# The delta rule's U by small transfers during its chain, and the inner norm in two VectorE passes

## The edit

SyncE no longer stores U to DRAM and loads it back behind the chain. At every step of the chain it sends the new chunk from SBUF to SBUF, one transfer of 16 rows of 512 bytes for each sequence, 64 in all, counted apart for the even and the odd tiles. GpSimd weighs the even tiles by kappa, VectorE the odd ones. The static product's tiles are ordered as even in one bank and odd in the other. The inner norm is two scalar_tensor_tensor operations for each tile, all on VectorE, and GpSimd's part of it is gone. `dve_gates` now stands behind the inner norm.

```diff
@@ -220,11 +219,9 @@
         ch_us = sem("chain_u_sb")
         ch_s = sem("chain_s_ps")
         ch_ss = sem("chain_s_sb")
-        u_out = [sem("u_out0"), sem("u_out1")]
-        u_in = [sem("u_in0"), sem("u_in1")]
+        u_in = [sem("u_in_even"), sem("u_in_odd")]
+        U_IN = 16 * NB * NJ // 2
         vn_ps = sem("vn_ps")
-        in_stats = sem("inner_stats")
-        in_pool = sem("inner_norm_pool")
 
         N_LAGS = C - 1
         n_of = [NJ * NB // 2 * (C - d) for d in range(1, C)]
@@ -273,18 +270,15 @@
             e.dma_start(fsc[:, :, :], w["hidden_scales"].rearrange("p (i k) -> p i k", i=4)).then_inc(ld_ffn, 16)
             e.dma_start(fs3[:, :], w["w3_s"].partition_broadcast(P)).then_inc(ld_ffn, 16)
 
-            e.wait_ge(ch_us, NJ)
-            for b in range(NB):
-                e.dma_start(u_scr[b].rearrange("(j t) d -> t j d", t=C),
-                            Uall[32 * b:32 * b + C, :, :]).then_inc(u_out[b // 2], 16)
-            for h in range(2):
-                e.wait_ge(u_out[h], 32)
-                e.dma_start(aN[:, 4 * h:4 * h + 4, :],
-                            u_scr[2 * h:2 * h + 2].rearrange("b (n p) d -> p (b n) d", p=P)).then_inc(u_in[h], 16)
+            for j in range(NJ):
+                f, row = divmod(j * C, P)
+                e.wait_ge(ch_us, j + 1)
+                for b in range(NB):
+                    e.dma_start(aN[row:row + C, 2 * b + f, :], Uall[32 * b:32 * b + C, j, :]).then_inc(u_in[f], 16)
             e.wait_ge(fs_ok, 1)
             e.wait_ge(fs_late, 1)
-            e.wait_ge(u_in[0], 16)
-            e.wait_ge(u_in[1], 16)
+            e.wait_ge(u_in[0], U_IN)
+            e.wait_ge(u_in[1], U_IN)
             e.dma_start(fh1[:, :, :], w["h1T"].rearrange("(k p) f -> p k f", p=P)).then_inc(ld_ffn, 16)
             e.dma_start(fh2[:, :, :], w["h2T"].rearrange("(k p) f -> p k f", p=P)).then_inc(ld_ffn, 16)
             for f in phases["sync"]:
@@ -427,6 +421,9 @@
             e.tensor_scalar(kap[:, :], kap[:, :], sc[:, 10:11], 1.0, ALU.mult, ALU.add).then_inc(kap_ok, 1)
             e.wait_ge(ld_g0, 32)
             e.tensor_tensor(bN[:, :, :], xN[:, :, :], g0[:, 1:2, :].broadcast_to([P, NT, D]), ALU.add).then_inc(kap_ok, 1)
+            e.wait_ge(kap_ok, 6)
+            e.wait_ge(u_in[0], U_IN)
+            by_kappa(e, 0).then_inc(kap_ok, 1)
 
         def act_delta(e):
             e.wait_ge(ld_k, 16)
@@ -584,59 +581,43 @@
                 m.then_inc(ch_s, 1)
             e.wait_ge(ch_us, NJ)
             for n in range(NT):
-                m = e.matmul(ps[:, n // 4, (n % 4) * P:(n % 4 + 1) * P], kT[:, n * P:(n + 1) * P], W0[:, :],
+                m = e.matmul(ps[:, n % 2, (n // 2) * P:(n // 2 + 1) * P], kT[:, n * P:(n + 1) * P], W0[:, :],
                              start=True, stop=True)
             m.then_inc(vn_ps, 1)
             EARLY["pe_gates"](e)
 
+        def by_kappa(e, f):
+
+            a8 = aN[:, f:NT:2, :].rearrange("p n (h k) -> p n h k", k=DH)
+            k8 = kap[:, :].rearrange("p (n h) -> p n h", n=NT)[:, f:NT:2, :]
+            return e.tensor_tensor(a8, a8, k8.unsqueeze(3).broadcast_to([P, NT // 2, 16, DH]), ALU.mult)
+
         def dve_delta_out(e):
 
-            e.wait_ge(kap_ok, 6)
-            EARLY["dve_gates"](e)
+            e.wait_ge(ld_g0, 32)
             e.wait_ge(vn_ps, 1)
-            for h in range(2):
-                q = slice(4 * h, 4 * h + 4)
-                e.wait_ge(u_in[h], 16)
-                a8 = aN[:, q, :].rearrange("p n (h k) -> p (n h) k", k=DH)
-                done(e.tensor_tensor(a8, a8, kap[:, 64 * h:64 * h + 64].unsqueeze(2).broadcast_to([P, NT * 8, DH]), ALU.mult))
-                done(e.scalar_tensor_tensor(zN[:, q, :], ps[:, h, :].rearrange("p (n d) -> p n d", d=D), 2.0, aN[:, q, :],
+            for f in range(HALVES):
+                q = slice(f, NT, 2)
+                e.wait_ge(u_in[f], U_IN)
+                if f == 0:
+                    e.wait_ge(kap_ok, 7)
+                else:
+                    done(by_kappa(e, f))
+                done(e.scalar_tensor_tensor(zN[:, q, :], ps[:, f, :].rearrange("p (n d) -> p n d", d=D), 2.0, aN[:, q, :],
                                             ALU.mult, ALU.subtract))
-                for n in range(4 * h, 4 * h + 4):
+                for n in range(f, NT, 2):
                     done(e.bn_stats(stats[:, n, :], zN[:, n, :]), wait=(n == NT - 1))
             norm_stats(zN, True, 0, NT)
-            e.nop().then_inc(in_stats, 1)
-            inner_norm(e, 0, N_IN, done)
-            for n in range(N_IN):
-                done(e.bn_stats(stats[:, n, :], zN[:, n, :]), wait=False)
-            e.wait_ge(in_pool, NT - N_IN + 2)
-            for n in range(N_IN, NT):
-                done(e.bn_stats(stats[:, n, :], zN[:, n, :]), wait=(n == NT - 1))
-            layer_norm(zN, xN, ln_out, stats_taken=True)
-
-        N_IN = 6
-
-        def inner_norm(e, first, last, step):
-
-            e.wait_ge(ld_g0, 32)
-            for n in range(first, last):
-                step(e.tensor_scalar(aN[:, n, :], zN[:, n, :], mv[:, n, 0:1], rs_y[:, n:n + 1], ALU.subtract, ALU.mult),
-                     n == last - 1)
-            q = slice(first, last)
-            step(e.tensor_tensor(aN[:, q, :], aN[:, q, :], g0[:, 0:1, :].broadcast_to([P, last - first, D]), ALU.mult))
-            step(e.tensor_tensor(zN[:, q, :], aN[:, q, :], bN[:, q, :], ALU.add))
-
-        def pool_inner_norm(e):
-            e.wait_ge(in_stats, 1)
-            count = [0]
-
-            def step(i, wait=True):
-                count[0] += 1
-                i.then_inc(in_pool, 1)
-                if wait:
-                    e.wait_ge(in_pool, count[0])
-            inner_norm(e, N_IN, NT, step)
-
-        phases = {"sync": [], "pool": [pool_delta, pool_inner_norm], "act": [act_delta], "dve": [dve_delta, dve_delta_out], "pe": [pe_delta]}
+            for n in range(NT):
+                done(e.scalar_tensor_tensor(aN[:, n, :], zN[:, n, :], mv[:, n, 0:1], g0[:, 0, :], ALU.subtract, ALU.mult),
+                     wait=(n == NT - 1))
+            for n in range(NT):
+                done(e.scalar_tensor_tensor(zN[:, n, :], aN[:, n, :], rs_y[:, n:n + 1], bN[:, n, :], ALU.mult, ALU.add),
+                     wait=(n == NT - 1))
+            EARLY["dve_gates"](e)
+            layer_norm(zN, xN, ln_out)
+
+        phases = {"sync": [], "pool": [pool_delta], "act": [act_delta], "dve": [dve_delta, dve_delta_out], "pe": [pe_delta]}
 
         EARLY = {}
```

More of the change, by code:

```diff
@@ L172, in decoder @@
         y_tok = nc.dram_tensor("y_tok", [T, D], F32, kind="Internal").ap()
-        u_scr = nc.dram_tensor("u_scr", [NB, S, D], F32, kind="Internal").ap()
         k_scr = nc.dram_tensor("k_scr", [NB, 3, AD, AH * S], BF16, kind="Internal").ap()
```

## What the kernel has to compute

```python
x_act = tanh(x)                              # q = k = x_act
static_out = einsum('bld,ed->ble', x_act, W) # v
def step(S, (k_t, v_t, q_t)):                # for every head, d = 8
    S = lam * S
    u = beta * (v_t - S.T @ k_t)
    S = S + outer(k_t, u)
    return S, S.T @ q_t
y = static_out + o_dyn
attn = (y - mean(y)) * rsqrt(var(y) + 1e-5) * ln_gamma + ln_beta
x = layernorm(x + attn)
...                                          # five more parts
```

## The kernel as it stood

| | before |
|---|---|
| time, median of 3 runs (range) | 501.92 us (500.13 to 503.52) |
| profiled execution: its own time, span | 498.08 us, 496.3 us |
| TensorE busy, share of the span | 320.4 us, 65% |
| VectorE busy | 266.7 us, 54% |
| ScalarE busy | 157.0 us, 32% |
| GpSimd busy | 106.7 us, 21% |
| chain that ended last, by engine | PE 53%, DVE 26%, DMA 7%, issue 5% |

### One profiled run, no edit

The page is one execution under the profiler, slowest core; times in us unless marked ns, Lnnn a source line. Parts: engine busy times, 40 slices in busy tenths (PEclk is TensorE's granted clock), DMA queues, the critical chain, the costliest instruction groups (busy, mean ns, idle before and its releaser), DMA issues.

```text
span 496.3 us, 7543 instructions
## 1 busy us (share of the span) xinstructions
PE 320.4 (65%) x2807; PEld 206.1 (42%) x2807; DVE 266.7 (54%) x862; ACT 157.0 (32%) x274; POOL 106.7 (21%) x135
## 2 busy tenths in 40 slices
PE   2920366604697080795299937389878849999992
PEld 1520244503585050684167726115434334444462
DVE  3599544196568951362678866397865073100005
ACT  4895111002353011352030061205646714321110
POOL 1079992030000007677200000700000000000000
PEclk9965555655599556699589967657999988999997
DMA  8999100450000201610100032430300000000001
GB/s 154 247 194 230 30 4 4 73 183 0 1 2 0 74 1 43 181 32 9 44 0 2 1 55 40 53 46 1 62 8 3 0 2 1 0 1 0 0 1 42
DMA packets 33540, 22.62 MB, mean 46 GB/s; under 512 B 6151, under 2 KB 31119, under 8 KB 33312
## 3 DMA queue, kind: packets, MB, share of 16 engines
q1 hardware_dynamic: 32576, 21.07, 20.0%
q0 software_dynamic: 928, 1.06, 0.7%
HBM read 16.17 MB, written 5.13 MB: 43 GB/s over the span
## 4 chain that ended last, share of the span: by engine, by line
PE 53%; DVE 26%; DMA 7%; issue 5%; POOL 3%; ACT 2%; SPq 2%; DVEq 1%; ACTq 0%; POOLq 0%
PE ps L1758 11%; PE ps L1478 4%; PE ps L1513 3%; DVE work L392 3%; PE ps L1201 3%; PE ps L552 3%; PE ps L357 3%; PE ps L1501 2%; DVE S L533 2%; DVE ps L399 2%; POOL y_tok L999 2%; PE ps L582 2%; PE ps L885 2%; PE ps L571 2%; PE ps L1748 2%
## 5 line engine op out<-in xcount | busy, mean ns | idle before, releaser
L1758 PE MATMUL ps<-work,arena 128*128 128x512 f32 x128 | 55.1, 592 | 0.0
L1580 ACT ACTIVATE work<-ps 128x512 f32<-128x512 f32 x64 | 36.1, 597 | 36.4 <-PE ps L1501 36.2
L357 PE MATMUL ps<-cst,xNe 128*128 128x128 f32 x40 | 10.4, 411 | 57.0 <-DVE xNe L330 57.0
L1633 DVE TENSOR_REDUCE mS<-ps 128x2 f32<-128x512 f32 x64 | 40.1, 681 | 11.2 <-PE ps L1478 11.2
L1758 PEld LDWEIGHTS ps<-work,arena 128*128 128x128 f32 x128 | 24.3, 190 | 30.6 <-issue 30.6
L341 DVE TENSOR_TENSOR zN<-ps,xNe 128x512 f32<-128x512 f32 x4 | 2.8, 692 | 63.3 <-PE ps L1767 59.7
L366 ACT COPY xT<-ps 128x512 f32<-128x512 f32 x10 | 5.9, 585 | 83.5 <-PE ps L357 83.5
L357 PEld LDWEIGHTS ps<-cst,xNe 128*128 128x128 f32 x40 | 6.7, 170 | 60.2 <-issue 37.7
L1784 ACT ACTIVATE work<-ps,fsc 128x512 f32<-128x512 f32 x16 | 10.3, 688 | 45.9 <-PE ps L1758 45.9
L994 POOL DMA_INDIRECT xs_scr<-xNe,pos x8 | 7.9, 988 | 76.1 <-DVE pos L1100 73.9
L564 PE MATMUL ps<-cst,zN 32*128 32x32 f32 x64 | 5.2, 406 | 27.6 <-ACT work L469 27.6
(11 more groups left out here) (303 smaller groups left out, 780.6 us busy)
## 6 DMA issues: line engine op xcount, KB each, us to landing
w<-in_w SPq DMA_DIRECT2D x1, 1792.0 KB, 16.9
w<-in_w SPq DMA_DIRECT2D x2, 896.0 KB, 9.8
xs_scr<-zero SPq DMA_DIRECT2D x1, 1354.5 KB, 13.2
arena<-xs_scr SPq DMA_DIRECT2D x3, 451.5 KB, 4.7
arena<-in_h1T SPq DMA_DIRECT2D x1, 1024.0 KB, 5.5
arena<-in_h2T SPq DMA_DIRECT2D x1, 1024.0 KB, 7.7
work<-in_b SPq DMA_DIRECT2D x1, 896.0 KB, 4.2
k_scr<-work SPq DMA_DIRECT2D x4, 192.0 KB, 2.5
```

What stands on the lines that cost most here:

```text
L357: nc.tensor.transpose(ps[:, banks[h], (n % 4) * P:(n % 4 + 1) * P], src[:, n, :], K("ident")).then_inc(xt_ps, 1)
L1580: e.activation(Pb[:, t % 8, :], ps[:, lbank(t), :], ACT.Exp).then_inc(ap_sb, 1)
L1633: e.tensor_reduce(mS[:, b % 2, 4 * hp + f:4 * hp + f + 3:2], ps[:, SBANK[s % 3], :].rearrange("p (h k) -> p h k", h=2), AX.X, ALU.max, neg ...
L1758: i = e.matmul(ps[:, j % 8, :], wt[:, k, m * P:(m + 1) * P], src[:, blk, k, :], start=(k == 0), stop=(k == 3))
```

## Forecast, written ahead of the run

VectorE was taken to hold the path: the inner norm begins about 5.2 us earlier and takes about 4.4, the gate sums add about 2.6, reaching 108.5 against 111.42; 2.9 saved of 501.9 gives 499.0 us, range 495.8 to 501.9.

## Measured

Change in run time: +1.3%.

The changed kernel took 506.76 us (median of 6 runs, 506.27 to 511.53) against 501.42 us for the kernel before beside it: a ratio of 1.013, with a 95% interval of 1.0086 to 1.0175. It is slower, by 1.3%. The profiled execution was the slowest of the six, and its stretch behind the chain is correspondingly long; a second profile of the same kernel follows with the experiments.

What follows compares the result with a forecast made beforehand.

Steps and rivals of the forecast that it cites:

- the round trip through DRAM of U: Behind the chain, VectorE waited for it until 99.11 us; it leaves the path, so the first sum can start near 94.6.
- one product with kappa leaves VectorE: Before the inner norm, a 0.69 us product moves to GpSimd, leaving 6.87 of VectorE's 7.56 us.
- the gate sums come on: Behind the inner norm, TensorE's gate products wait for the first gate sum: about 2.6 us added, to 108.5 us.
- only the last chunk's four small transfers remain behind the chain: At the chain's end: each chunk's U goes out during the chain, about 2.3 us a chunk, leaving only these four.
- its strongest way to slower: SyncE: four 0.66 us issues take 2.64 us against 2.3 a chunk; landing near 101, time 504; slower by over 1%: 0.06.
- the rival: The SyncE backlog case: last landing near 101 instead of 95 us, time 504 us; slower by over 1% given 0.06.
- VectorE's first releaser: Behind the chain, TensorE's static product, ending 3.79 us after 90.81, at 94.6 us, releases VectorE's first sum.
- The two passes of the inner norm: Inner norm on VectorE alone: sixteen operations of 128 columns, about 4.4 us with the drain, to 105.9 us.
- From the first sum to the inner norm: VectorE's stretch ahead of the inner norm: 6.87 us instead of 7.56, so the norm begins near 101.5 us.

Runs made afterwards that it cites:

- two queues alone: The changed kernel with the transfers of sequences 2 and 3 issued by ScalarE instead of SyncE, gate sums left as changed: 499.84 us, ratio 0.999 to the kernel before.

## Afterwards

### Why the prediction was wrong

The forecast was 499.0 us, 2.9 less than before, from this sum: the round trip through DRAM of U (the chain's result, which VectorE needs for the norms) leaves the path, one product with kappa leaves VectorE, and the gate sums come on. The time was 506.76 us, 5.3 more than the 501.42 of the kernel before.

**The main cause: one queue cannot issue 64 transfers within the chain.** The step that failed is that only the last chunk's four small transfers remain behind the chain. It priced the landing of the last transfers and put the issue of all the earlier ones at nothing. A chunk has 2.3 us, so each of its four issues may take 0.575 us. Measured are 0.59 us and 0.04 between two, 2.5 us a chunk, and nine issues during the chain took 1.2 to 1.8 us. SyncE fell behind from the first chunks: in one profile of the changed kernel 22 of the 64 transfers were still to be issued when the chain's last copy ended, and the last issue began 13.8 us behind that copy; in another profile it was 11.1. VectorE stood for 9.99 and 7.29 us in them before the odd tiles, where the round trip through DRAM had left a wait of 2.6 us, and that behind work that had to be done anyway. With half of the transfers issued by ScalarE, the same 64 transfers and the same bytes, the wait was gone and the time fell by 7.0 us, from 506.84 to 499.84. With half of the bytes in each transfer an issue still took 0.59 us and the time stayed at 507.88, against 502.76 for the kernel before beside it (one run each): the bytes are not what costs.

The ordinary issue is the smaller part of this. An estimate from the first profile: 64 issues at 0.635 us from start to start, from 57.9 us on, would have begun the last at 97.9, 5.5 us behind the chain, and with its 1.7 us to land it would have held VectorE, free at 97.9, for 1.7 us and not for 9.99. The other 8 us are the nine long issues.

The Trainium skill's page "DMA: Bandwidth & Descriptors", section "Issuing engines are not separate DMA queues", says that issuing from several engines only saves the sequencer's time, which is "usually small relative to the DMA itself". The trace agrees that this time is what was saved; it was not small here, 0.59 us against a median of 1.8 us from issue to landing in the first profile.

The prediction named a backlog on SyncE as its strongest way to slower, with a landing near 101 us and 504 us as the time, outside its range, and gave slower by over 1% a chance of 0.06. The row under it was in hand: the median of the four old stores' issues was 0.66 us, above the 0.575 us that a step allows. By that row the rival was the likelier case. It was right in kind and too mild in size: it counted the ordinary issues, whose backlog it put at about what the estimate above gives, and not the long ones, and the last landing was near 108 us in the first profile.

**The second cause: the moved gate sums cost 4.1 us and not 2.6.** The gate sums (the context's share of the next part's gates: two short VectorE operations with sixteen TensorE products between them) filled a wait before. The prediction saw that they come on the path, and took TensorE's part at 2.1 us from where it stood. There it followed the static product (TensorE's eight tiles of v, from which VectorE takes U) without a pause, at a granted clock of 0.93 of 2.4 GHz. In its new place TensorE had been idle for 21.57 us, the granted clock was 0.50, as it had been all through the static product and the pause, and the same sixteen products took 3.58 us. With the gate sums put back ahead of VectorE's wait, as the only edit, they took 2.15 us, at a granted clock of 0.85, and the time fell by 4.6 us, to 502.24. U was still late in that run, so the gate sums again filled a wait. The Trainium skill's page "TensorE: Matmul & The Clock Gate", section "What's actually happening", has an idle array fall to 1.2 GHz; the trace of the kernel before agrees, at 0.93 under the gate products and 0.50 from 98 to 116 us, while TensorE had no work.

**What held.** The static product became VectorE's first releaser (its first sum began 3.94 us behind the last copy). The two passes of the inner norm took 4.45 us (113.10 to 117.55) where 4.4 were forecast. From the first sum to the inner norm VectorE needed 6.7 us once U no longer held it, where 6.87 were forecast. With two queues alone the stretch from the chain's last copy to the second norm's statistics was 19.2 us against 20.7 before: about the 2.9 us of the forecast less the 1.5 that the gate sums cost more. With both causes removed it was 17.7 us, a gain of 3.0 that could still be had; the time of that kernel, 498.34 against 499.95 us, is not clear of noise (ratio 0.9941 to 1.0013).

### What to carry to other kernels

Before a large transfer is cut into many small ones "under" a loop, count the issues of one step and set their time on one queue against the step, with room for single issues of two to three times the usual: here a transfer of 16 rows cost its queue the same 0.59 us at 8 KB as at 4 KB, and the backlog grew with every step and came due at the end. Work that fills a wait costs nothing there as long as the wait lasts; moved elsewhere it costs its time, and for TensorE here that time at the lower clock, 3.58 us for 2.15. A rival that a row of the profile already prices is to be weighed by that row and not by how the change was meant.

### What was not expected

- An issue of an SBUF-to-SBUF transfer of 16 rows takes SyncE 0.59 us, with 512 or 256 bytes a row, while most of its weight loads from DRAM shortly ahead of the chain took 0.43 us in the same profile.
- Every four to six issues, about 4 us apart, one took 1.2 to 1.8 us, nine in all in the first profile, and only while the chain ran; behind its last copy all took 0.59. They add about 8 us, as 64 issues at 0.635 us make 40.6 of the 48.9 us. What they go with stands in the trace: while the chain ran, nine transfers of 16 KB of the kind "instruction" ran on the DMA queue q8, and behind it none until 142 us. The row of the DMA queues, 57.9 to 92.9 us (packets, MB, share of 16 engines):

```profile
q8 instruction: 9, 0.15, 1.9%
```

- Each of the nine long issues overlaps one of these transfers and ends 0.33 to 0.39 us behind its end; the 50 issues that overlap none took at most 0.60 us. The same holds for every issue of over 1 us in the other five profiles with small transfers, on either queue (with two queues the longest were 1.68 and 1.82 us). The kernel before has eight such transfers in the same stretch and no small transfers beside them, so they do not come from the issues. That they are what holds the issue is read from these times alone; no run moved them, and the mechanism stays open. The long issues added 8.1 us in the first profile of the changed kernel and 5.6 in the second, which is most of the 2.7 us between their waits.
